# Hybrid convolution-attention block: alpha folded into V's weights, q and k split from PSUM, softmax products on GpSimd, A^T ahead of the one-hot products, lanes numbered on ScalarE

### What does this kernel compute?

```python
q = einsum('mc,bcn->bmn', Wq, xf) + bq      # MID = 32 rows
k = einsum('mc,bcn->bmn', Wk, xf) + bk
v = einsum('oc,bcn->bon', Wv, xf) + bv
wmat = softmax(einsum('bmi,bmj->bij', q, k), axis=-1)
x = alpha[0] * einsum('bcj,bij->bci', v, wmat) + x
t = to_tokens(x)                            # (4, 1024, 256)

n = ln_t(t)
prods = einsum('pd,bsd->bps', proxy, n)     # 16 proxies
y = cumsum(prods[..., None] * n[:, None], axis=2)
w = softmax(prods / sqrt(16), axis=1)
t = t + einsum('bps,bpsd->bsd', w, y)

flat = ln_t(t).reshape(-1, 256)
top_vals, top_idx = top_k(flat @ gate_w.T, 2)
top_w = softmax(top_vals)
for e in range(8):                          # combine: top_w at the two chosen experts
    out += combine[:, e:e+1] * (gelu(flat @ w1[e] + b1[e]) @ w2[e] + b2[e])
t = t + out
```

### Which lines change?

Seven edits:

- Alpha multiplies V's weights, their extended columns and the bias once at the start; the multiplication of each tile's softmax scale by alpha goes.
- q and k go from PSUM straight into the stacked fp32r tile: ScalarE adds the bias and writes the high part, VectorE makes the remainder from PSUM in one operation (`low_qk`). The fp32 copy `qkf`, and the cast of it, go.
- The proxies' softmax is parted: VectorE keeps the largest value, the sum and the reciprocal; GpSimd takes the subtraction and the product with the reciprocal (`relative`, `whole_weights`).
- Of the last image's 8 tiles, stage A now routes the first 2 instead of the first 4 (`EARLY`).
- TensorE's order in stage B: A^T of the next chunk and the transpose for the chunk after it come ahead of the one-hot products (`record`).
- The product of the lanes with the tile's number goes from GpSimd (one operation) to ScalarE (four); GpSimd keeps the step to the next tile's number.
- The zeroing at the start of stage B is reordered.

```diff
 XW = C + E
-REST = IT // 2
...
-    def softmax_in(self, dve, lo, hi, n):
-
-        m = hi - lo
-        prods = self.t[:, lo:hi, C:C + NP]
+    def largest(self, dve, lo, hi, n):
+
         dve.wait_ge(self.prods_d, n + 1)
-        dve.tensor_reduce(self.top[:, 0:m], prods, AX.X, ALU.max).then_inc(self.top_d, 1)
-        dve.wait_ge(self.inv_step, n * 6 + 6)
-        dve.wait_ge(self.top_d, n + 1)
-        dve.tensor_tensor(self.weights[:, lo:hi, :], prods, self.top[:, 0:m].unsqueeze(2).to_broadcast([P, m, NP]),
-                          ALU.subtract).then_inc(self.rel_d, 1)
+        dve.tensor_reduce(self.top[:, lo:hi], self.t[:, lo:hi, C:C + NP], AX.X, ALU.max).then_inc(self.top_d, 1)
+
+    def relative(self, pool, lo, hi, n):
+
+        pool.wait_ge(self.inv_step, n * 6 + 6)
+        pool.wait_ge(self.top_d, n + 1)
+        pool.tensor_tensor(self.weights[:, lo:hi, :], self.t[:, lo:hi, C:C + NP],
+                           self.top[:, lo:hi].unsqueeze(2).to_broadcast([P, hi - lo, NP]), ALU.subtract).then_inc(self.rel_d, 1)
 
     def exponential(self, act, lo, hi, n):
         act.wait_ge(self.rel_d, n + 1)
         act.activation(self.weights[:, lo:hi, :], self.weights[:, lo:hi, :], ACT.Exp, scale=float(NP) ** -0.5
                        ).then_inc(self.exp_d, 1)
 
-    def softmax_out(self, dve, lo, hi, n):
-        m = hi - lo
-        weights, total = self.weights[:, lo:hi, :], self.total[:, 0:m]
+    def sums_of_weights(self, dve, lo, hi, n):
+        total = self.total[:, lo:hi]
         dve.wait_ge(self.exp_d, n + 1)
-        dve.tensor_reduce(total, weights, AX.X, ALU.add).then_inc(self.total_d, 1)
+        dve.tensor_reduce(total, self.weights[:, lo:hi, :], AX.X, ALU.add).then_inc(self.total_d, 1)
         dve.wait_ge(self.total_d, n * 2 + 1)
         dve.reciprocal(total, total).then_inc(self.total_d, 1)
-        dve.wait_ge(self.total_d, n * 2 + 2)
-        dve.tensor_tensor(weights, weights, total.unsqueeze(2).to_broadcast([P, m, NP]), ALU.mult).then_inc(self.weights_d, 1)
-
-
-BATCHES = ((0, NT - 2 * IT), (NT - 2 * IT, NT - IT), (NT - IT, NT - REST), (NT - REST, NT))
+
+    def whole_weights(self, pool, lo, hi, n):
+        weights = self.weights[:, lo:hi, :]
+        pool.wait_ge(self.total_d, n * 2 + 2)
+        pool.tensor_tensor(weights, weights, self.total[:, lo:hi].unsqueeze(2).to_broadcast([P, hi - lo, NP]),
+                           ALU.mult).then_inc(self.weights_d, 1)
+
+
+BATCHES = ((0, NT - 2 * IT), (NT - 2 * IT, NT - IT), (NT - IT, NT - IT + EARLY), (NT - IT + EARLY, NT))
 LAST = len(BATCHES) - 1
 
...
                                        ALU.subtract).then_inc(v_ok, 1)
+                static = isinstance(b, int)
+                if not more:
+                    tok.relative(pool, *BATCHES[0], 0)
                 for par in range(2):
                     for part in range(2):
                         if more and (par, part) == (0, 1):
                             pool.wait_ge(x_hi, b + 3)
                             pool.tensor_tensor(xl[:, :, :], xraw[:, :, :], xh[:, :, :].bitcast(F32),
                                                ALU.subtract).then_inc(x_split, 1)
+                        if not more and (par, part) == (1, 0):
+                            tok.relative(pool, *BATCHES[2], 2)
                         pool.wait_ge(w_hi, (b * 4 + (par * 2 + part + 1)) * 2)
                         at, n = part * W2AT, W2AT // 2
...
                                            wbuf[:, par, at:at + n].bitcast(F32), ALU.subtract).then_inc(w_lo, 1)
-                        if more and isinstance(b, int) and (par, part) == (0, 1):
+                        if static and more and (par, part) == (0, 1):
                             tok.products(pool, fixed, *BATCHES[0], 0)
-                        if not more and par == 0:
-                            tok.products(pool, fixed, *BATCHES[1 + part], 1 + part)
+                        if not more and (par, part) == (0, 0):
+                            tok.products(pool, fixed, *BATCHES[1], 1)
+                        if not more and (par, part) == (0, 1):
+                            tok.products(pool, fixed, *BATCHES[2], 2)
+                            tok.relative(pool, *BATCHES[1], 1)
+                            tok.whole_weights(pool, *BATCHES[0], 0)
+                if not more:
+                    for n in (1, 2):
+                        tok.whole_weights(pool, *BATCHES[n], n)
 
             images(pool, image)
             pool.wait_ge(padding_out, 16)
 
         @block.scalar
         def _(act):
-            for s in (exped, pt_hi, qk_full, v_hi):
+            for s in (exped, pt_hi, qk_hi, v_hi):
                 act.sem_inc(s, CREDIT)
 
             def load_x(b):
                 act.dma_start(xraw[:, :, :], x_ch[bass.ds(b, 1)].rearrange("a (k p) n -> p (a k) n", p=P)
                               ).then_inc(x_in, 16)
 
-            def whole_qk(b, kind):
+            def high_qk(b, kind):
                 act.wait_ge(qk_mm, done(b * 2 + kind))
-                act.wait_ge(turned, done(b * IT - 2 + kind))
-                act.activation(qkf[:, kind], (ps_sc, ps_pt[0])[kind][0:3 * MID, :], ACT.Identity,
-                               bias=bqk[:, kind:kind + 1]).then_inc(qk_full, 1)
+                act.wait_ge(scored, done(b * IT - 1))
+                act.activation(qk3[:, kind], (ps_sc, ps_pt[0])[kind][0:3 * MID, :], ACT.Identity,
+                               bias=bqk[:, kind:kind + 1]).then_inc(qk_hi, 1)
 
             def image(b, more):
                 def high_v(ch):
...
@@ -430,9 +445,11 @@
                         hi_tile(it + 1)
                     if it + 2 < IT:
                         exp_tile(it + 2)
-                    if not more and it in (REST, IT - 2):
-                        n = 1 + it // (IT - 2)
-                        tok.exponential(act, *BATCHES[n], n)
+                    if not more and it == 1:
+                        tok.exponential(act, *BATCHES[0], 0)
+                    if not more and it == IT - 2:
+                        for n in (1, 2):
+                            tok.exponential(act, *BATCHES[n], n)
                     if it == 2 and more:
                         act.wait_ge(x_in, (b + 2) * 16)
                         act.wait_ge(v_mm, done(b * 4 + 3))
@@ -442,9 +459,7 @@
 
                         load_x((b + 2) % B)
                 if more:
-                    whole_qk(b + 1, 1)
-                if isinstance(b, int) and b == B - 2:
-                    tok.exponential(act, *BATCHES[0], 0)
+                    high_qk(b + 1, 1)
 
             load_x(0)
...
@@ -476,22 +491,22 @@
                 dve.tensor_tensor(xl[:, k], xraw[:, k], xh[:, k].bitcast(F32), ALU.subtract).then_inc(x_split, 1)
             dve.wait_ge(consts, 64)
             dve.wait_ge(ext_mm, 1)
-            dve.tensor_copy(wv_raw[:, :, C:CW], ps_wide.rearrange("p (k n) -> p k n", k=KT)).then_inc(ext_d, 1)
+            dve.tensor_scalar(wv_raw[:, :, C:CW], ps_wide.rearrange("p (k n) -> p k n", k=KT), alb[:, 0:1], None, ALU.mult)
+            dve.tensor_scalar(wv_raw[:, :, 0:C], wv_raw[:, :, 0:C], alb[:, 0:1], None, ALU.mult).then_inc(ext_d, 1)
             dve.tensor_copy(tok.sums[:, :], ps_sums[:, 0:EXT])
-            dve.tensor_copy(bvb[:, 0, C:CW], ps_sums[:, EXT:2 * EXT]).then_inc(ext_d, 1)
+            dve.tensor_scalar(bvb[:, 0, C:CW], ps_sums[:, EXT:2 * EXT], alb[:, 0:1], None, ALU.mult)
+            dve.tensor_scalar(bvb[:, 0, 0:C], bvb[:, 0, 0:C], alb[:, 0:1], None, ALU.mult).then_inc(ext_d, 1)
             dve.wait_ge(ext_d, 2)
             dve.tensor_copy(wvh[:, :, :], wv_raw).then_inc(wsm_hi, 1)
             dve.wait_ge(wsm_hi, 2)
             dve.tensor_tensor(wvl[:, :, :], wv_raw, wvh[:, :, :].bitcast(F32), ALU.subtract).then_inc(wsm_ok, 1)
 
-            def stack(b, kind):
-
-                dve.wait_ge(qk_full, done(b * 2 + kind))
-                dve.wait_ge(scored, done(b * IT - 1))
-                dve.tensor_copy(qk3[:, kind], qkf[:, kind]).then_inc(qk_hi, 1)
+            def low_qk(b, kind):
+
+                at = slice(MID, 2 * MID) if kind == 0 else slice(2 * MID, 3 * MID)
                 dve.wait_ge(qk_hi, done(b * 2 + kind))
-                at = slice(MID, 2 * MID) if kind == 0 else slice(2 * MID, 3 * MID)
-                dve.tensor_tensor(qk3[at, kind], qkf[at, kind], qk3[at, kind].bitcast(F32), ALU.subtract).then_inc(qk_ok, 1)
+                dve.scalar_tensor_tensor(out=qk3[at, kind], in0=(ps_sc, ps_pt[0])[kind][at, :], scalar=bqk[at, kind:kind + 1],
+                                         in1=qk3[at, kind].bitcast(F32), op0=ALU.add, op1=ALU.subtract).then_inc(qk_ok, 1)
 
...
@@ -521,20 +536,18 @@
                     if more and it < 2:
                         tok.mean_var(dve, it * IT, (it + 1) * IT, 0, it == 1)
                     if more and it == IT - 2:
-                        tok.softmax_in(dve, *BATCHES[0], 0)
```

(100 more changed lines are left out.)

### What did one profiled run look like?

The page is one execution under the profiler, slowest core; times in us unless marked ns, Lnnn a source line. Parts: engine busy times, 40 slices in busy tenths (PEclk is TensorE's granted clock), DMA queues, the critical chain, the costliest instruction groups (busy, mean ns, idle before and its releaser), DMA issues.

```text
span 820.9 us, 18490 instructions
## 1 busy us (share of the span) xinstructions
PE 726.5 (88%) x5437; PEld 687.8 (84%) x5439; DVE 500.5 (61%) x1095; ACT 320.7 (39%) x608; POOL 415.4 (51%) x480
## 2 busy tenths in 40 slices
PE   5898998988958768637999999999999999999993
PEld 4897897978846556427999999999999999999993
DVE  3787787877774898892545554555545455545551
ACT  2663854735723545223332233223323332332230
POOL 1473574775554454346355564555546555545233
PEclk9999999999988899878999999999999999999998
DMA  7659477494552132222364752756555545554222
GB/s 246 220 196 419 148 269 300 154 326 187 205 206 78 53 105 85 72 79 67 97 188 143 255 150 41 248 154 174 188 177 154 141 144 160 140 145 144 27 28 28
DMA packets 45872, 130.14 MB, mean 159 GB/s; under 512 B 5184, under 2 KB 35520, under 8 KB 41216
## 3 DMA queue, kind: packets, MB, share of 16 engines
q1 hardware_dynamic: 30560, 104.86, 34.1%
q0 software_dynamic: 13904, 19.45, 14.1%
q10 hardware_dynamic: 1360, 5.24, 1.6%
HBM read 186.80 MB, written 47.59 MB: 286 GB/s over the span
## 4 chain that ended last, share of the span: by engine, by line
PE 52%; issue 1%; DMA 1%; POOL 1%; DVE 0%; POOLq 0%; ACT 0%; DVEq 0%
PE ps_h L73 9%; PE ps_h L74 8%; PE ps_h L75 8%; PE ps_y L73 8%; PE ps_y L75 8%; PE ps_y L74 8%; PE ps_x L1585 2%; DMA out_tok<-y,to_row 0%; POOL out_tok L1460 0%; DMA x_rows<-normed,from_row 0%; POOLq L1383 0%; DVE yb L1540 0%; DVE xtl L1520 0%; DVE y L1547 0%; ACT xth L1485 0%
## 5 line engine op out<-in xcount | busy, mean ns | idle before, releaser
L1494 ACT ACTIVATE g<-ps_h,bias 128x256 f32<-128x256 f32 x288 | 120.9, 471 | 278.9 <-PE ps_h L75 278.8
L1460 POOL DMA_INDIRECT out_tok<-y,to_row x72 | 118.3, 1643 | 161.2 <-DVE y L1547 149.4
L73 PE MATMUL ps_h<-xth,wbuf 128*128 128x256 f32 x576 | 163.6, 284 | 3.3 <-issue 1.9
L73 PE MATMUL ps_y<-wbuf,gl 128*128 x576 | 164.4, 285 | 0.0
L74 PE MATMUL ps_h<-xtl,wbuf 128*128 128x256 f32 x576 | 163.5, 284 | 0.0
L75 PE MATMUL ps_h<-xth,wbuf 128*128 128x256 f32 x576 | 162.4, 282 | 0.0
L75 PE MATMUL ps_y<-wbuf,gh 128*128 x576 | 161.4, 280 | 0.0
L74 PE MATMUL ps_y<-wbuf,gh 128*128 x576 | 161.4, 280 | 0.0
L73 PEld LDWEIGHTS ps_h<-xth,wbuf 128*128 128x128 f32 x576 | 108.7, 189 | 3.7 <-issue 2.1
L75 PEld LDWEIGHTS ps_h<-xth,wbuf 128*128 128x128 f32 x576 | 110.1, 191 | 0.0
L74 PEld LDWEIGHTS ps_h<-xtl,wbuf 128*128 128x128 f32 x576 | 108.9, 189 | 0.0
(11 more groups left out here) (239 smaller groups left out, 1391.5 us busy)
## 6 DMA issues: line engine op xcount, KB each, us to landing
wbuf<-wsplit SPq DMA_DIRECT2D x71, 2048.0 KB, 7.4
wsplit<-wbuf SPq DMA_DIRECT2D x14, 2048.0 KB, 11.9
wraw<-in_w SPq DMA_DIRECT2D x16, 1024.0 KB, 7.7
raw<-in_x_ch ACTq DMA_DIRECT2D x5, 1024.0 KB, 9.1
normed<-x SPq DMA_DIRECT2D x8, 528.0 KB, 3.0
tok<-in_x_tok SPq DMA_DIRECT2D x1, 4096.0 KB, 16.7
out_tok<-tok SPq DMA_DIRECT2D x8, 512.0 KB, 3.8
x_rows<-normed,from_row POOLq DMA_INDIRECT x72, 3.3
```

The lines of the kernel that those rows point to most:

```text
L73: eng.matmul(out, ll, rh, start=first, stop=False)
L1460: pool.indirect_dma_start(out=out, out_offset=bass.IndirectOffsetOnAxis(ap=to_row[:, par, s:s + 1], axis=0), in_=y[:, par, s, :], in_offse ...
L1494: last = act.activation(g[:, f, :], ps_h[:, q, f % 2, :], ACT.Gelu_apprx_tanh, bias=bias1[:, bass.ds(e, 1), f:f + 1].rearrange("p a f -> p ...
```

### How fast was the old version?

| what | value |
| --- | --- |
| time, median of 3 | 826.69 us (822.74 to 829.28) |
| profiled execution | 822.62 us, span 820.9 us |
| stage A | 0 to about 240 us |
| stage B | about 240 to 369 us |
| stage C | about 369 us to the end |
| TensorE busy, 12 to 68 us | 52.36 of 56.00 us, granted clock 1.00 |
| TensorE busy, 180 to 240 us | 47.15 of 60.00 us, granted clock 0.91 |
| VectorE busy, 288 to 300 us | 11.69 of 12.00 us, granted clock 1.00 |
| VectorE busy, 312 to 324 us | 10.06 of 12.00 us, granted clock 0.86 |
| VectorE takes up its next chunk (L1006) at | 292.16, 303.97, 317.44, 330.92, 344.46 us |
| ScalarE for one chunk | L931 2.07 us and 2.06 us, L961 1.15 us, L951 0.28 us, L954 1.09 us |

### What was predicted before the run?

The prediction took TensorE to bound stage A and VectorE stage B. Stage A's 9 us, less 1 us given back, plus stage B's 10 us made 18 us: 826.7 to 809 us, range 800 to 819.

### Did it help?

Change in run time: -5.0%.

The changed kernel takes 784.45 us (median of 4 runs, 782.07 to 785.68) against 824.88 us before on the same chip: ratio 0.950, 95% interval 0.945 to 0.955.

| stretch | before, us | after, us | difference |
| --- | --- | --- | --- |
| stage A, up to the first load of stage B | 239.60 | 221.23 | -18.4 |
| from there to VectorE's first chunk of stage B | 18.9 | 19.3 | +0.4 |
| first to last chunk taken up (7 periods) | 85.97 | 67.09 | -18.9 |
| last chunk to the first transpose of stage C | 30.95 | 28.68 | -2.3 |
| stage C | 445.5 | 447.2 | +1.7 |

A forecast was written before the change was run, and what follows sets the result against it.

The forecast's parts named there:

- VectorE bounds stage B: Stage B: VectorE sets the pace, without idle time in some chunks and waiting only for A^T in others.
- GpSimd's lane product stretched its cell passes: Stage B: cell passes, 0.49 us each, stretched beside GpSimd's 2.05 us product; moving it to ScalarE saves 1.5 us a chunk.
- the wait for A^T goes: Stage B: with A^T ahead of the one-hot products, most of the 7.9 us of waits for it goes.
- a floor of 11.2 us for the chunk: Stage B: ScalarE's passes and waits, nearly 11 us, limit the chunk period to about 11.2 us, saving 10 us over eight chunks.
- ScalarE's ring: Stage B: ScalarE's passes plus some 2 us a chunk waiting for GpSimd's step and preparation, nearly 11 us in all.
- the size of the period before: Stage B: the chunk period before the change, taken as 11.8 us without a wait and 13.5 us with one.
- half of stage A's waits: Stage A: of 20 us of waits and slow small products, a little under half is gained, 9 us.
- 1 us given back by GpSimd's products at the end of stage A: End of stage A: GpSimd's two softmax products after the last sums cost about 1 us of the gain.
- The rival: Stage B: ScalarE and GpSimd do not overlap VectorE's marking, 17 us lost, 835 us; slower by over 1% given 0.04.

### Why the prediction had the right direction and less than half of the size

The main cause of the 40.4 us: in three places the change takes away work of VectorE that stood still while GpSimd worked on SBUF (the passes for q and k, stage A's softmax products, the cells), and it takes A^T out from behind TensorE's one-hot products. In the profiles stage A lost 18.4 us and stage B about 21 us. In stage B's six periods from the second chunk on, 18.9 us shorter in all, the cells account for 10 us and the wait for A^T for 7.9 us. Taken back one at a time, the parts cost 11.6 us (q and k by copies in SBUF), 11.3 us (one-hot products first), 4.8 us (stage A's softmax products on VectorE) and 2.7 us (alpha for each tile); a product on GpSimd beside the cells, in place of the one that left, costs 10.4 us. That makes 40.8 us, close to the whole gain; in the profiles the three taken back in stage A lengthen it by 12.1, 5.3 and 1.4 us, 18.8 where 18.4 were gained. But each of these figures is uncertain by about 5 us, alpha's is not clear of that, and a part need not cost in the changed kernel what it cost before: the wait for A^T came to 11.3 us there and had been 7.9 us. The sum supports the account and does not prove it complete. Two edits were not tried alone: the routing of 2 instead of 4 tiles of the last image in stage A, and the order of the zeroing, whose stretch got 0.4 us longer.

**Right: VectorE bounds stage B, and GpSimd's lane product stretched its cell passes.** The prediction put 1.5 us for a chunk on this; the passes fell by (0.490 - 0.279) x 64 / 8 = 1.7 us. A pass was not made slower: the median was 275 ns before and 278 ns after, but the longest fell from 2.015 to 0.297 us. One added GpSimd product of 1.93 us, whose result nobody reads, brought 2.014 us back, and the period went from 10.0 to 11.6 us; a cell that started 0.03 us after the product ended 0.08 us after it. The Trainium skill, page SBUF — State Buffer, section Who interferes with whom, says that VectorE and GpSimd share a pair of ports as an exclusive lock: of two instructions that both need it, the later one blocks until the first has ended. The trace agrees, with these 0.08 us.

**Right: the wait for A^T goes.** It was 7.9 us in stage B and is zero after; with the one-hot products first again it was 11.3 us in six chunks. TensorE's granted clock rose as well, from 0.86 (300 to 336 us, before) to 1.00 (246 to 306 us, after); how much of the wait came from the lower clock was not separated.

**Wrong: a floor of 11.2 us for the chunk.** The prediction added up ScalarE's passes of a chunk and its waits for GpSimd, got nearly 11 us (its terms make 10.65 us), and let that set the period. This cut its gain in stage B to 10 us; its two other terms, 1.5 us a chunk and the 7.9 us of waits, would have made 20 us, near what came. ScalarE's ring does take about that long: its pass that numbers the lanes by part starts at 256.40, 266.96, 277.14 and 287.70 us, 10.2 to 10.6 us apart. But it is no floor in eight chunks. VectorE needs ScalarE's lanes only when it marks the next chunk's, and in the chunk taken up at 277.63 us the lanes were done at 279.88 us and the next marking began at 284.74 us: a lag of half a microsecond for each chunk fits into 4.9 us of slack. VectorE ran without idle time (11.7 to 11.8 of 12 us in each stretch from 258 to 306 us), and its own work, 10.0 us, was the period. The lane passes also took 1.69 us, not the 2 us assumed.

**Wrong: the size of the period before.** The sum saved 10 us over eight chunks down to 11.2 us, as if the mean before were about 12.45 us. From the second to the last chunk, 265.83 to 344.46 us, the six periods average 13.1 us. The same stretch shrank by 3.1 us a period. The last chunk's own cell passes, behind its take-up, brought part of the 2.3 us gained there. Stage B so gave about 21 us where 10 us were forecast.

**Wrong: half of stage A's waits.** The prediction took 9 us, a little under half of 20 us of waits, and left out the 4.2 us for the exponential. Stage A gained 18.4 us. The halving rested on no row. The waits of TensorE ahead of the scores, 14.2 us under three names, fell to 1.7 us, and they had two causes. The 10.0 us without a releaser or for q and k were one lateness: with q and k by copies in SBUF again, a subtraction stood still beside GpSimd's (5.52 us instead of 1.22 us), and 8.6 us of them came back. The 4.2 us for the exponential stayed away there (1.1 us) and came back with the softmax products on VectorE (3.7 us). Conversely, of the 6.9 us counted for the transposed weights' remainder 4.7 us stayed.

**Wrong: 1 us given back by GpSimd's products at the end of stage A.** They end at 219.4 us, and stage B starts at 221.23 us: SyncE was waiting 5.9 us for a store of the split weights to land (waits of SyncE after; the kernel before has the same 5.9 us, and 1.8 us for TensorE):

```profile
SPq L325 <- DMA wsplit<-wbuf: 5.9, 1, 5.9
```

That store waits for GpSimd's remainder of the last weights, whose last pair began at 226.52 us before and 209.71 us after, and GpSimd reached it only after a wait for VectorE (6.66 us for the last image's mean and variance before, 6.57 us for its largest values after). So VectorE's lateness in the last image also reached the stage's end by way of GpSimd. With the softmax products on VectorE it was VectorE's last product, at 226.1 us, that ended the stage.

**The rival.** The ring of ScalarE and GpSimd did not add to the period; the 2.1 us a chunk by which the prediction saw the kernel end slower never came up.

### What carries over to other kernels?

Where VectorE and GpSimd work side by side, look at the least, median and greatest duration of each form: a median near the least with a greatest as long as GpSimd's operation is time spent standing still, and reading one operand from PSUM, moving the small operation to the other engine, or giving the long one to ScalarE took it away here. What such a stall costs depends on whether it lies on the path: 32 mostly stalled operations on one element, 33.5 us in all, cost 2.7 us, within the noise, and 29.0 us of partly stalled passes ahead of the scores cost 11.6 us. A ring of two engines is a floor only when its lag has no slack left over the number of rounds. Waits under different names ahead of one matmul may be one lateness, to be counted in full, or several: here taking one edit back brought back two of the names, and another the third.

### What did the runs show of the hardware that was not expected?

A VectorE operation on one element for each partition took 0.148 us at least and 3.309 us at most, with GpSimd's subtractions of about 4.6 us beside it. The subtraction of q's remainder with one operand in PSUM and one in SBUF never stood still (1.28 us each of eight times), while the one with both in SBUF took up to 5.52 us beside the same GpSimd work.
